# Attention units placed beside the weighted values, scores moved first in the self attentions, denominators gathered by transfers

### What does this kernel compute?

```python
# self attention, 16 heads of 8 features (layer 0: causal; layer 1: a bias per distance)
scores = einsum('bhqd,bhkd->bhqk', Q, K) * scale          # 56 x 56
weights = softmax(where(causal, scores, NEG_INF))         # layer 1: softmax(scores + phi_bias)
attn = einsum('bhqk,bhkd->bhqd', weights, V)
x = layernorm(x + concat @ Wo.T + bo)
# context attention of layer 0, 16 heads, 1500 keys a sequence
scores = einsum('bhqk,bhsk->bhqs', qh, kh) * inv_sqrt_dk  # 56 x 1500
attn = softmax(scores, axis=-1)
ctx = einsum('bhqs,bhsk->bhqk', attn, vh)
x = layernorm(x + ctx @ W_o.T + b_o)
```

### Which lines change?

In the self attentions the scores of pair t come first in the step, and the bias of pair t+1 is laid down in two halves later in step t; the result of pair t-2 is transposed between the two halves of the transposes; ScalarE's order follows. In the context attention the six key and value units move to odd chunks, just ahead of the weighted values; shift, denominators and output come behind weighted values. The four denominator rows are gathered by transfers into a 112x16 tile, inverted there, and sent back; the matrix product then spreads the inverses, and VectorE multiplies from PSUM.

```diff
 # self attention, TensorE (step t)
+                if has(t, 0, PAIRS):
+                    pe.wait_ge(xs_ready, t + 1)
+                    pe.wait_ge(kbd_ready, 2 * t + 2)
+                    for g in range(GROUPS):
+                        strip = slice(32 * g, 32 * g + 32)
+                        for b in range(2):
+                            mm = nc.tensor.matmul(psS[QP * b:QP * (b + 1), g, 0:GC], q_pair[strip, u, b, :],
+                                                  Kbd[strip, u, b, :], start=False, stop=True, skip_group_check=True)
+                        if g % 2 == 1:
+                            mm.then_inc(s_ready, 1)
                 if has(t, 1, PAIRS + 1):
...
                         mm.then_inc(t_ready, 1)
-                if has(t, 2, PAIRS + 2):
-                    pe.wait_ge(o_moved, t - 1)
...
-                if has(t, 0, PAIRS):
...
+                        if half == 0 and has(t, 2, PAIRS + 1):
+                            turn_result(t, u)
+                if isinstance(t, int) and t == PAIRS + 1:
+                    turn_result(t, u)
+                if has(t, -1, PAIRS - 1):
+                    make_bias(t, 0)
...
-                    for b in range(2):
-                        for hp in range(H // 2):
+                    for hp in range(H // 2):
+                        if hp % 4 == 0:
+                            pe.wait_ge(t_moved, 2 * t - 1 + hp // 4)
+                        for b in range(2):
...
                     mm.then_inc(o_ready, 1)
                 if has(t, -1, PAIRS - 1):
+                    make_bias(t, 1)
...
+            def turn_result(t, u):
+                pe.wait_ge(o_moved, t - 1)
+                pe.wait_ge(vbd_ready, min(t + 1, PAIRS) if isinstance(t, int) else t + 1)
+                wait_pos(pe, ot_moved, t - 2)
+                nc.tensor.transpose(psOT[:, 0:128], O[:, u, :], core.ident[:]).then_inc(ot_ready, 1)
+
+            def make_bias(t, half):
+                wait_pos(pe, s_used, 2 * t + 1 + half)
+                for g in (2 * half, 2 * half + 1):
+                    for part in range(PARTS):
+                        nc.tensor.matmul(psS[:, g, 0:GC], ident_bf16[:],
+                                         bias_parts[:, part, :].unsqueeze(1).to_broadcast([128, HG, S]),
+                                         start=(part == 0), stop=False, skip_group_check=True)
 # context attention: the plan
-    PLAN = {0: [("K", 0)], 2: [("K", 1)], 4: [("K", 2), ("shift", 0)], 5: [("den", 0)],
-            6: [("V", 0)], 8: [("V", 1)], 10: [("V", 2)], 11: [("y", 0)]}
+    EARLY = {1: ("K", 0), 3: ("K", 1), 5: ("K", 2), 7: ("V", 0), 9: ("V", 1), 11: ("V", 2)}
+    LATE = [{3: ("shift", 0), 9: ("den", 0), 11: ("y", 0)}, {3: ("shift", 0)}]
 # queue
+        def den_row(g):
+            return sums[R * g + 24:R * g + 25, :, :, :].rearrange("p a b c -> p (a b c)").rearrange("p (r w) -> p r w", w=16)
...
-                    if not first:
-                        stack_keys()
+                if h == 0 and units.has("den", s):
+                    sp.wait_ge(o_moved, s)
+                    for g in range(GROUPS):
+                        sp.dma_start(den[28 * g:28 * g + 28, :], den_row(g)).then_inc(den_gathered, 16)
+                    sp.wait_ge(rden_made, i)
+                    for g in range(GROUPS):
+                        sp.dma_start(den_row(g), den[28 * g:28 * g + 28, :]).then_inc(rden_spread, 16)
+                if units.has("K", s) and not first:
+                    stack_keys()
 # TensorE, per chunk
-                    for kind, k in Units.AFTER[u % 2][c]:
-                        if units.has(kind, s):
-                            make[kind](s, u, i, k)
+                    make_unit(s, u, i, Units.EARLY.get(c))
                     if c % TAIL == TAIL - 1:
...
+                    make_unit(s, u, i, Units.LATE[u % 2].get(c))
 # VectorE, per chunk
-                    if h == 0 and units.has("den", s) and 5 <= c < 5 + HG:
...
-                        nc.vector.reciprocal(den[:, j, :, :], den[:, j, :, :]).then_inc(rden_made, 1)
...
-                            nc.vector.tensor_tensor(den[:], sums[:], den[:], ALU.mult).then_inc(heads_made, 1)
+                    if h == 1 and c == 0 and has(s, 3, B + 1):
+                        add_output(s - 1, i)
...
+                    if h == 0 and units.has("den", s) and c == 5:
+                        dve.wait_ge(den_gathered, 16 * GROUPS * i)
+                        nc.vector.reciprocal(den[:], den[:]).then_inc(rden_made, 1)
+                    if h == 0 and units.has("den", s) and c == 10:
+                        units.wait_ready(dve, s, i, ("den", 0))
+                        wait_pos(dve, ready["y"], i - 1)
+                        nc.vector.tensor_tensor(heads[:].rearrange("p a b c -> p (a b c)"),
+                                                sums[:].rearrange("p a b c -> p (a b c)"),
+                                                psE[:, units.slot(h, ("den", 0)), 0, 0:BLK],
+                                                ALU.mult).then_inc(read["den"], 1)
 # ScalarE: the copy of the spread denominators is gone
```

More of the change, by code:

```diff
@@ L362, in step @@
                         mm.then_inc(t_ready, 1)
-                if has(t, 2, PAIRS + 2):
-                    pe.wait_ge(o_moved, t - 1)
-                    pe.wait_ge(vbd_ready, min(t + 1, PAIRS) if isinstance(t, int) else t + 1)
-                    wait_pos(pe, ot_moved, t - 2)
-                    nc.tensor.transpose(psOT[:, 0:128], O[:, u, :], core.ident[:]).then_inc(ot_ready, 1)
-                if has(t, 0, PAIRS):
[L369 to L378, removed]
-                        for b in range(2):
[L380 to L383, removed]
+                        if half == 0 and has(t, 2, PAIRS + 1):
[4 more added lines that the diff above has]
+                    make_bias(t, 0)
                 if has(t, 2, PAIRS + 2):
@@ L387, in step @@
                 if has(t, 1, PAIRS + 1):
-                    pe.wait_ge(t_moved, 2 * t)
                     pe.wait_ge(vbd_ready, t)
                     wait_pos(pe, o_moved, t - 1)
-                    for b in range(2):
-                        for hp in range(H // 2):
+                    for hp in range(H // 2):
+                        if hp % 4 == 0:
+                            pe.wait_ge(t_moved, 2 * t - 1 + hp // 4)
+                        for b in range(2):
                             mm = nc.tensor.matmul(
@@ L483, in step, with move_turned @@
                 v = 1 - u
-                if has(t, 1, PAIRS + 1):
[L485 to L489, removed]
+                def move_turned(half):
+                    act.wait_ge(t_ready, 2 * t - 1 + half)
+                    wait_pos(act, o_ready, t - 1)
+                    nc.scalar.copy(PTr[:, 4 * half:4 * half + 4, :],
+                                   psT[0:PT, half, :].rearrange("p (h c) -> p h c", c=128)).then_inc(t_moved, 1)
+                if has(t, 1, PAIRS + 1):
+                    move_turned(0)
                 if has(t, 2, PAIRS + 2):
@@ L498, in step @@
                         nc.scalar.copy(dst, src).then_inc(ot_moved, 1)
+                if has(t, 1, PAIRS + 1):
+                    move_turned(1)
                 if has(t, -1, PAIRS - 1):
@@ L526 @@
     PER_STEP = {"exp": CHUNKS, "V": 3, "K": 3, "shift": 1, "den": 1, "y": 1}
-    PLAN = {0: [("K", 0)], 2: [("K", 1)], 4: [("K", 2), ("shift", 0)], 5: [("den", 0)],
-            6: [("V", 0)], 8: [("V", 1)], 10: [("V", 2)], 11: [("y", 0)]}
-    AFTER = [[[unit for unit in plan.get(c, []) if h == 0 or unit[0] not in ("den", "y")] for c in range(CHUNKS)]
-             for h, plan in enumerate((PLAN, PLAN))]
+    EARLY = {1: ("K", 0), 3: ("K", 1), 5: ("K", 2), 7: ("V", 0), 9: ("V", 1), 11: ("V", 2)}
+    LATE = [{3: ("shift", 0), 9: ("den", 0), 11: ("y", 0)}, {3: ("shift", 0)}]
+    AFTER = [[[plan[c] for plan in plans if c in plan] for c in range(CHUNKS)]
+             for plans in ((EARLY, LATE[0]), (EARLY, LATE[1]))]
     ORDER = [[unit for c in range(CHUNKS) for unit in [("exp", c)] + after[c]] for after in AFTER]
@@ L617, in context_attention @@
         sums = sb("c0_sums", [128, HG, 2, S])
-        den = sb("c0_den", [128, HG, 2, S])
+        heads = sb("c0_heads", [128, HG, 2, S])
+        den = sb("c0_den", [PT, 16])
         psE = ps("c0_psE", [128, 2, 2, 512])
@@ L630, in context_attention @@
         stacked = [sem(f"c0_stacked{v}") for v in range(2)]
-        rden_made = sem("c0_rden_made")
+        den_gathered, rden_made, rden_spread = (sem(f"c0_{n}") for n in ("den_gathered", "rden_made", "rden_spread"))
         k_hi_made, k_split, top_made, ident_made = (sem(f"c0_{n}") for n in (
             "k_hi_made", "k_split", "top_made", "ident_made"))
-        max_ready, max_read, av_done, o_moved, heads_made = (sem(f"c0_{n}") for n in (
-            "max_ready", "max_read", "av_done", "o_moved", "heads_made"))
```

(29 more changed lines are left out.)

### What did one profiled run look like?

The page is one execution under the profiler, slowest core; times in us unless marked ns, Lnnn a source line. Parts: engine busy times, 40 slices in busy tenths (PEclk is TensorE's granted clock), DMA queues, the critical chain, the costliest instruction groups (busy, mean ns, idle before and its releaser), DMA issues. The chain is left out here.

```text
span 1556.2 us, 44739 instructions
## 1 busy us (share of the span) xinstructions
PE 1289.0 (83%) x17559; PEld 917.6 (59%) x17559; DVE 1018.9 (65%) x2390; ACT 820.5 (53%) x1334; POOL 511.9 (33%) x544
## 2 busy tenths in 40 slices
PE   5986299999999999999998759997896897763695
PEld 2775036666666666666666537775775465442695
DVE  3554278888888888888887256665554454336796
ACT  1443218777777777777776552223443375543122
POOL 3221666666566666665660030001211000003000
PEclk9876559999999999999999859998996799885798
DMA  4000333232333333233220020004600399933300
GB/s 113 2 0 15 106 127 104 98 110 94 97 110 110 110 110 106 94 106 106 87 88 32 2 81 1 1 0 152 173 0 16 98 284 254 261 108 136 84 2 25
DMA packets 57880, 140.12 MB, mean 90 GB/s; under 512 B 21104, under 2 KB 30688, under 8 KB 56832
## 3 DMA queue, kind: packets, MB, share of 16 engines
q1 hardware_dynamic: 57728, 137.88, 29.5%
HBM read 92.65 MB, written 0.95 MB: 60 GB/s over the span
## 5 line engine op out<-in xcount | busy, mean ns | idle before, releaser
L917 DVE TENSOR_REDUCE c_thirds<-c_ring 112x1 f32<-112x500 f32 x768 | 481.3, 671 | 91.6 <-PE c_ring L791 88.5
L1011 ACT ACTIVATE c_P<-c_psE 125x896 f32<-125x896 f32 x384 | 350.9, 919 | 120.2 <-PE c_psE L834 118.1
L791 PE MATMUL c_ring<-c_Kst,c_Qst 64*112 64x500 f16 x768 | 172.8, 395 | 17.9 <-DVE c_thirds L917 12.5
L834 PE MATMUL c_psE<-c_Qst,c_Kst 64*125 64x112 f16 x3072 | 168.6, 229 | 17.6 <-ACT c_P L1011 9.7
L738 POOL TENSOR_TENSOR c_k_hi<-c_keys_f,c_one 128x500 f16<-128x500 f32 x96 | 98.1, 1022 | 218.4 <-ACT c_keys_f L984 191.7
L846 PE MATMUL c_psO<-c_P,c_V 125*32 125x168 f32 x3072 | 168.7, 313 | 0.0
L834 PEld LDWEIGHTS c_psE<-c_Qst,c_Kst 64*125 64x125 f16 x3072 | 118.5, 134 | 75.3 <-ACT c_P L1011 46.9
L709 POOL TENSOR_TENSOR c_ctx_lo<-c_ctx_f,c_ctx_hi 128x500 f16<-128x500 f32 x96 | 109.1, 1137 | 7.5
L741 POOL TENSOR_TENSOR c_k_lo<-c_keys_f,c_k_hi 128x500 f16<-128x500 f32 x96 | 108.9, 1135 | 7.5
L849 PE MATMUL c_psO<-c_P,c_V 125*32 125x56 f32 x3072 | 108.5, 213 | 0.0
L849 PEld LDWEIGHTS c_psO<-c_P,c_V 125*32 125x32 f32 x3072 | 100.1, 110 | 9.9
(11 more groups left out here) (317 smaller groups left out, 2656.5 us busy)
## 6 DMA issues: line engine op xcount, KB each, us to landing
c_ctx_f<-in_ctxT SPq DMA_DIRECT2D x32, 750.0 KB
c_Kst<-c_k_hi SPq DMA_DIRECT2D x64, 375.0 KB
c_ctxT<-in_ctxT SPq DMA_DIRECT2D x32, 750.0 KB, 23.9
c_rows<-in_ctx SPq DMA_DIRECT2D x32, 672.0 KB
c_Kst<-c_k_lo SPq DMA_DIRECT2D x32, 375.0 KB
c_Qst<-c_q_hi SPq DMA_DIRECT2D x64, 56.0 KB
m_spread<-m_flat SPq DMA_DIRECT2D x8, 392.0 KB, 7.6
c_mask<-in_mask SPq DMA_DIRECT2D x32, 82.0 KB
```

The lines of the kernel that those rows point to most:

```text
L791: nc.tensor.matmul(ring[k % Units.RING][0:PT, 0:THIRD], Qst[v][strips[half], g, 2 * half:2 * half + 2, :], Kst[v][strips[half], g, THIRD * ...
L834: mm = nc.tensor.matmul(psE[0:CHUNK, units.slot(h, unit), half, PT * g:PT * (g + 1)], Kst[u][rows, g, CHUNK * c:CHUNK * (c + 1)], Qst[u][r ...
L917: nc.vector.tensor_reduce(thirds[:, tile, third:third + 1], ring[k % Units.RING][0:PT, 0:THIRD], AX.X, ALU.max).then_inc(max_read, 1)
L1011: nc.scalar.activation(P[:, c % P_SLOTS, :, :].rearrange("p g (a n) -> p a g n", a=2), psE[0:CHUNK, units.slot(u % 2, ("exp", c)), :, 0:2 ...
```

### How long did it take before?

| what | value |
|---|---|
| time, median of 3 runs | 1574.81 us (1554.81 to 1577.04) |
| the profiled execution's own time, and its span | 1557.99 us, 1556.2 us |
| TensorE matmul busy | 1289.0 us (83%) |
| VectorE busy | 1018.9 us (65%) |
| ScalarE busy | 820.5 us (53%) |
| maximum reductions on VectorE (768) | 481.3 us |
| exponentials of the context attention (384) | 350.9 us |

### Faster or slower?

Run time went up by 3.1%.

The changed kernel takes 1618.11 us, median of 4 runs (1614.33 to 1624.96), against 1572.06 us (1554.81 to 1577.04) before: a ratio of 1.0313, 95% interval 1.0237 to 1.0388. It is slower by 3%; its profiled execution has a span of 1612.5 us.

| stretch | before, us | after, us | difference |
|---|---|---|---|
| to the end of the layer 0 self attention | 144.7 | 109.7 | -35.0 |
| from there to the first copy of sums | 112.2 | 117.2 | +5.0 |
| first to last copy of sums (context attention) | 629.9 | 722.4 | +92.5 |
| from there to the layer 1 self attention | 185.3 | 191.1 | +5.8 |
| layer 1 self attention | 109.9 | 87.7 | -22.2 |

The account below looks back on a forecast made before the run. It took TensorE to set the self-attention step once waits went, and to limit the cross attention. From 1574.8 us it took 23 (self attentions), 20 (units) and 16 (reciprocals): about 1516 us, range 1478 to 1550.

Parts of the forecast that it names:

- The self attentions: Layers 0 and 1: scores first and bias ahead let maximum and exponential run under the transposes; 23 us gained.
- 0.7 us of waiting in a step: Self attentions: some 0.7 us of a 7.07 us step is waiting, counted as won over about 32 steps, 23 us.
- 6.3 us of a step as TensorE's own work: Self attentions: TensorE's own work fills about 6.3 us of the 7.07 us step and sets it after the change.
- The busy share and the clock of 0.91: Self attention: TensorE busy 17.92 of 20 us at granted clock 0.91, the basis for its own work per step.
- The units beside the weighted values: Layer 0 cross attention: moving six units in 31 steps saves changes between half-row and full-row products; 20 us gained.
- the 0.31 us lost behind a key unit: Cross attention: next scores start 0.52 us after the last key product, products follow by 0.21; loss put on row changes.
- a third of 58: Cross attention: six units in 31 steps would give 58 us if all loss went; a third counted, 20 us.
- four maxima in a row press on three banks: Cross attention: given as one reason to count only a third of the units' 58 us; no own size.
- The reciprocals: Cross attention: four 0.84 us reciprocals every second step, 3.4 us of VectorE, go; 1 us in 16 steps, 16 us gained.
- The named danger: Cross attention: late gathered denominators hold VectorE, delay key stacking; 4 us in 16 steps, near 1580 us; no own chance.

### Why was the prediction wrong?

It forecast 1516 us, faster; the kernel became 3% slower, at 1618 us. **The main cause is the new order of work around TensorE's PSUM buffers in the context attention.** PSUM is the memory that its products are written to; a slot or bank of it is free again when VectorE or ScalarE has read it. The new order cost 110 us: with the six key and value units put back between the chunks and VectorE's two new reads put ahead of its reductions, and all else of the change left, the kernel took 1508.3 us. Each has its own part: the units put back alone gave 1571.4 us, the reads put first alone 1577.6 us. With the self attentions of the change and nothing else of it, the kernel took 1504.1 us; so what is left of the change in the context attention (the transfers, the small reciprocals, the new places of the shift and the stacking of keys) together moved the time by nothing that can be told from zero.

- **The self attentions: right in mechanism, a third of the size.** The prediction counted 0.7 us of waiting in a step, 23 us in all, and took 6.3 us of a step as TensorE's own work. Alone they brought 67 us (1504.1 against 1571.5 us for the kernel before beside it). In layer 0 a step fell from 7.07 to 4.36 us. The failed step is the reading of the busy time as work: it was partly work at half clock. The busy share and the clock of 0.91 that the prediction used are from layer 1, the step of 7.07 us is from layer 0, where the clock is lower (columns: the stretch, its us, busy us and instructions of TensorE, its weight loads, VectorE, ScalarE and GpSimd, then TensorE's granted clock and the transfers):

```profile
120.00:140.00 20.00, 17.73 (x172) 14.31 (x173) 8.88 (x27) 7.53 (x16) 0.00 (x0) 0.70 0.00 1
```

  In the windows of one such step the clock is 0.54 and 0.50, the lower level of 1.2 GHz, after an idle time of 0.60 us that ends at 120.41 (the next step's is 0.69 us):

```profile
120.40:121.00 0.60, 0.59 (x5) 0.60 (x6) 0.51 (x3) 0.27 (x1) 0.00 (x0) 1.00 0.00 0
121.00:122.40 1.40, 1.40 (x9) 1.39 (x8) 0.49 (x2) 0.59 (x1) 0.00 (x0) 0.54 0.00 0
122.40:123.50 1.10, 1.10 (x6) 0.60 (x5) 0.00 (x0) 0.85 (x3) 0.00 (x0) 0.50 0.00 0
123.50:124.50 1.00, 1.00 (x18) 0.35 (x17) 0.00 (x0) 0.46 (x2) 0.00 (x0) 0.50 0.00 0
124.50:126.70 2.20, 2.20 (x42) 1.99 (x34) 2.04 (x4) 0.58 (x1) 0.00 (x0) 0.99 0.02 7
```

  Some 3.5 us of the 7 ran at the lower level. The transposes, bias and scores that run there take 3.57 us by their starts, and 2.17 us in the changed kernel, whose clock in this stage is 1.00: that is 1.4 us a step. The wait itself gave 0.4 us, as 0.26 us of it stays. The third part was not in the sum at all: the loop over heads and sequences was swapped, and the products of the weighted values went from 1.83 to 1.11 us. With the old loop kept, the kernel took 1538.8 us and a step 5.2 us. The Trainium skill, page "TensorE: Matmul & The Clock Gate", Part 3, says that small products at different tile positions of the array can run at the same time, and that a column position follows from where the output starts. The swapped loop alternates between outputs at partitions 0 and 64, and its shorter time fits that. The Trainium skill, page "Perfetto Trace Analysis" (section "Identifying the Most-Contended Engine"), says that matmul busy time is a poor measure of how close TensorE is to its limit. The trace agrees, if for a reason of its own: 17.7 busy us of 20 went with a clock of 0.70.

- **The units beside the weighted values: counted as 20 us gained, and it was a loss of 47 us (69 us once the two reads were put first).** Two steps failed. The first is the reading of the gap: the prediction took the 0.31 us lost behind a key unit as the price of changing between half-row and full-row products. It was a wait for ScalarE. The scores behind a key unit write the PSUM slot of the chunk before, and start, with the load of their weights (PEld), when the exponential that reads this slot is done. In the kernel before:

```profile
500.63 0.92 ACT L1011 ACTIVATE c_P<-c_psE 125x896 f32<-125x896 f32 x1 [1.76 <-PE c_psE L834]
501.60 0.30 PEld L834 LDWEIGHTS c_psE<-c_Qst,c_Kst 64*125 64x125 f16 x8 [0.62 <-ACT c_P L1011]
```

  In 56 of the 58 places where scores follow a key unit they start 0.05 us after the exponential's end. Behind 28 of 93 value units the exponential had ended earlier, and there the scores start 0.15 us after the start of the unit's last product, whose like follow each other by 0.06: the change from full to half rows costs about 0.09 us, not 0.31. The wait did go with the move, 0.52 to 0.30 us behind a key unit, which leaves the same 0.09. So there was little to win: 0.22 us behind each of three key units in some 30 steps is 20 us, an estimate from these rows; that the prediction put 20 us too, a third of 58, is luck. The second failed step is the burst: four maxima now follow each other with no unit between them on three banks, while VectorE takes 2.44 us for their four reductions; the fourth waits, and two chunks with a value unit take 3.51 instead of 2.93 us. The prediction named "four maxima in a row press on three banks" and used it only to shrink its gain; no sum was made of when the first bank comes free. On average VectorE had slack there (50.25 of 60 us busy around 500 us in the kernel before), but the slack lies outside the burst. Nor was it the ring of banks alone: with the fourth maximum moved behind a weighted value the wait on the reductions fell from 44.0 to 3.0 us, the units' waits on exponentials that held their slot grew from 13.5 to 63.1 us, and the kernel took 1692.6 us, more than these waits explain.

- **The reciprocals: 16 us were counted, and they were spent.** VectorE's four reciprocals became one of 0.24 us, as said. What failed is the tacit step that nothing takes their place on the path: before, a ScalarE copy of 0.53 us emptied the slot of the denominators; now the slot is held until VectorE has done two reductions and the multiplication, 1.88 us for TensorE in every second step, and the output's slot likewise, up to 1.6 us. Putting both reads ahead of the reductions gave 41 us, or 63 us with the units put back too. With units and reads put right a pair of steps takes 40.15 us against 41.27 before, so a gain of 1.1 us a pair is there: the step with denominators wins 1.7 us, the other loses 0.6, as the shift in its new place makes TensorE wait for ScalarE (20.4 us in 30 times, against 7.8 us in 15 before). But the last step shows the way over the transfers with nothing beside it, 9.5 us of TensorE waiting, once, against 5.0 us before.

- **The named danger did not come.** The gathered denominators were in time: the small reciprocal follows the reductions without a wait in the 14 steady steps, and TensorE waited for stacked keys 1.1 us once in the whole trace.

### What carries over to other kernels?

Before an order of work is changed for the engine that sets the end, write down for each buffer it shares who empties it, what stands ahead of that reader in its own queue, and whether the buffers cover a burst; an average share of the reader says nothing of this. Before a gap is put down to the kind of product, look at what ended just ahead of its end: here an exponential ended 0.05 us before it, nearly every time. A read that frees a scarce bank belongs ahead of longer work on the reader's queue: here moving two reads ahead of two reductions was worth 41 to 63 us. And look at the granted clock inside a step, of the same stage, before calling busy time work: here products at half clock cost 1.4 us a step, twice the gap of 0.7 us that went with them.

### What did the runs show of the hardware?

In the layer 0 self attention before, an idle time of 0.60 to 0.69 us in a step of 7 us went with half clock for 3.5 us of the step, from 0.6 us after the idle time ended, though TensorE was busy again by then. In the context attention a wait of 1.88 us in every even step was followed by half clock in six of fourteen steps with the units put back, and in two of fourteen in the changed kernel. Why it came in some and not in others was not settled.

A change from full-row to half-row products showed little loss in the kernel before: where nothing held their slot, the scores started 0.15 us after the start of a value unit's last product, where the unit's own products follow each other by 0.06 us.
